# High parts of the weights on GpSimd, wz and wh planes in turn in every own group, and part 0's attention between the last planes

## The chip, the cores and the metric

The kernel runs on the 8 cores of one Trainium2 chip, each with its own slice of the tokens and no exchange between them. The metric is the device time in microseconds (us) of the slowest core. The engines are called PE (TensorE), ACT (ScalarE), DVE (VectorE), POOL (GpSimd) and SP (SyncE, which issues most transfers). PSUM is used as eight banks of 512 f32 columns.

## What is computed

```
mod = silu(c) @ wmod -> sa, ca, ga, sb, cb, gb        # gates kept at least 0.25 in size
h = layernorm(x) * (1 + ca) + sa
xin, skip = silu(h@W1 + b1), silu(h@W2 + b2)          # 128 -> 512
z = sigmoid(xin@Wz + bz); b = z * (xin@Wh + bh)       # 512 -> 512
s[t] = (1 - z[t]) * s[t-1] + b[t]                     # scan over the sequence
x = x + ga * ((skip + s)@Wo + bo)
h = layernorm(x) * (1 + cb) + sb
g = (layernorm(h)*ln_g + ln_b) @ attn_w + attn_b + h
y = gelu(g@w1[e] + b1[e]) @ w2[e] + b2[e]             # one expert per block of 256 tokens
x = x + gb * gelu(y@next_w + next_b)
```

There are 4 sequences of 1024 tokens of width 128, and outputs are f32.

## The kernel before

Two cores share a sequence. Each gets eight tiles of 128 tokens: four *front* tiles, from which only the state of the scan is wanted (for the first half of a sequence they are zeros and the state is dropped), and four *own* tiles, whose output it makes. Feature planes of 128 lie on partitions and tokens along columns, so the width of 512 is J = 4 planes.

Most products are made in f16 with a correction: a value v is split into a high part hi = f16(v) and a low part lo = f16(v - hi), and `product` (L870) adds w_hi·v_hi, w_lo·v_hi and w_hi·v_lo in one PSUM bank. A plane of wz or wh is four such triples, twelve matmuls. Every weight thus needs a scaled high part and then, on DVE, a low part (`split_lo`, L529). Before the change POOL makes the high parts of w1 and wz (`split_hi`, L297), ACT those of w2, wh, up0, up1 and wo (L378, L382, L489).

There is no planner in the kernel: each engine has its program written out by hand, runs it strictly in that order, and waits on counting semaphores in front of an instruction. The order of the calls at the end of each engine's block therefore is the schedule.

The stages on PE are: the transposes of the normalised tiles (`transpose_n1`), W1 on the front tokens (`front_planes_high/low`), wz on the front tokens input plane by input plane into banks 4 to 7 (`gate_front(i)`: eight matmuls with xin_hi, then four with xin_lo), W1 and W2 on the own tokens (`own_planes`, `skip_planes`), wh on the front tokens (`hidden_front`). Then the own tokens come in three *groups* of 256, 128 and 128 columns, GROUPS 1, 2 and 3, which are *parts* 0, 1 and 2: `gate_plane(grp, j)` and `hidden_plane(grp, j)` for four j each. ACT turns a gate plane into z and a (L422, L424), DVE makes b from z and the hidden plane (`driven`, L591), scans (`scanned`, L602) and adds the skip (`summed`, L628), ACT takes its high part (`mixed_high`, L433), POOL its low part (`mixed_low`, L316), and `output_block(p, j)` multiplies by Wo. DVE then adds the residual and normalises twice with POOL's `rsqrt` between (`residual1` to `modulated2`, `stats3` to `variance3`), PE turns h2 (`turn_h2`), multiplies by the attention weights (`attention`), turns back (`attention_turn`), expands (`expand_high/low`), and contracts with the weights w2·next_w that `fold` made. `keep_busy` are matmuls with zeros.

Before the change a group's four gate planes come ahead of its four hidden planes; output block 0 stands between hidden planes 1 and 2 of group 2; part 0's `turn_h2` and `attention` stand behind the last plane. On DVE the four own tiles are normalised (`normalised1`, L571) and `turned1_full` (L577) makes the f32 copy from which xm_lo is taken.

## Time and profile before

| | us |
|---|---|
| median of 3 runs | 82.73 (82.62 to 82.81) |
| the profiled execution's own time | 82.41 |
| its span on the slowest core, first to last instruction | 80.9 |
| spans of the eight cores | 79.2 to 80.9 |
| busy: PE, DVE, ACT, POOL | 73.7, 56.3, 46.4, 23.2 |

Busy times overlap. The chain of work that ended last is 82% PE. The granted clock is 1.000 on the slowest core (core 1), whose trace is read throughout. What lies outside the span, 1.5 us, is the launch and the end of the program.

### The profile page before, as it was taken

To read this page: it belongs to the slowest core of one execution; us is meant where nothing else is said; L and a number is where in the kernel's file an instruction comes from. 1 tells how busy PE (TensorE), PEld (TensorE's weight loads), DVE (VectorE), ACT (ScalarE), POOL (GpSimd) and SP (SyncE) were. 2 spreads that over 40 slices of the span, in tenths; PEclk is the share of its full clock that TensorE was granted. 3 is DMA by queue.
4 is the path that set the end of the run, shared out by engine and by line. 5 is a ranking of instruction groups with operands and counts; after the bars stand their busy time and mean duration, and the time that the engine had idled before them with its cause. 6 is when DMAs were issued, how large, how long until landed. Compare 5 with 4: busy or idle time off the path is not lost.

```text
span 80.9 us, 2040 instructions; the slowest of 8 cores (79.2 to 80.9 us)
## 1 busy us (share of the span) xinstructions
PE 73.7 (91%) x602; PEld 51.3 (63%) x602; DVE 56.3 (70%) x159; ACT 46.4 (57%) x104; POOL 23.2 (29%) x41
## 2 busy tenths in 40 slices
PE   0999459999999999999999999999999999989950
PEld 0363324446464444454468898999999999669940
DVE  2077773979969987019999908998899998752330
ACT  3312226996330899999954740378357812884940
POOL 5015363950300000992000000335426602740000
PEclk9999999999999999999999999999999999999999
DMA  0747899987541000000000000000000000000022
GB/s 0 227 122 161 225 366 326 253 262 173 202 188 44 0 0 4 0 0 0 0 8 0 0 0 0 0 4 8 0 0 12 0 0 0 0 12 0 4 69 61
DMA packets 3035, 5.52 MB, mean 68 GB/s; under 512 B 336, under 2 KB 976, under 8 KB 3024
## 3 DMA queue, kind: packets, MB, share of 16 engines
q1 hardware_dynamic: 2880, 5.33, 22.7%
q8 instruction: 5, 0.08, 0.4%
q10 hardware_dynamic: 144, 0.07, 0.3%
q14 instruction: 6, 0.05, 0.2%
HBM read 5.13 MB, written 0.26 MB: 67 GB/s over the span
## 4 chain that ended last, share of the span: by engine, by line
PE 82%; DMA 8%; DVE 2%; issue 2%; ACT 1%; SPq 1%; POOL 1%; DVEq 0%; ACTq 0%; POOLq 0%
PE bank L872 15%; PE bank L873 15%; PE bank L876 15%; PE bank L938 9%; DMA w_raw<-w 8%; PE bank L1085 5%; PE bank L942 4%; PE bank L1071 2%; PE bank L1004 2%; PE bank L1032 2%; PE bank L1001 1%; PE bank L1057 1%; PE bank L905 1%; PE bank L1065 1%; PE bank L1058 1%
## 5 line engine op out<-in xcount | busy, mean ns | idle before, releaser
L876 PE MATMUL bank<-xin_lo,wh_hi 128*128 128x128 f16 (+2 forms) x64 | 15.9, 272 | 0.0
L872 PE MATMUL bank<-xin_hi,wh_hi 128*128 128x128 f16 (+2 forms) x64 | 15.9, 272 | 0.0
L873 PE MATMUL bank<-xin_hi,wh_lo 128*128 128x128 f16 (+2 forms) x64 | 15.9, 272 | 0.0
L599 DVE SCALAR_TENSOR_TENSOR bb<-bank,bh,z 128x128 f32<-128x128 f32 (+2 forms) x16 | 7.4, 465 | 6.2 <-ACT z L422 4.2
L307 POOL TENSOR_TENSOR rstd<-var_eps,minus_half 128x2 f32<-128x2 f32 (+1 forms) x10 | 6.6, 661 | 12.9 <-DVE var_eps L553 12.9
L422 ACT ACTIVATE z<-bank,lead_sb 128x128 f32<-128x128 f32 (+2 forms) x16 | 7.5, 472 | 4.3 <-PE bank L876 4.2
L872 PE MATMUL bank<-xin_hi,wz_hi 128*128 128x128 f16 (+1 forms) x48 | 9.8, 237 | 0.0
L876 PE MATMUL bank<-xin_lo,wz_hi 128*128 128x128 f16 (+1 forms) x48 | 9.8, 237 | 0.0
L873 PE MATMUL bank<-xin_hi,wz_lo 128*128 128x128 f16 (+1 forms) x48 | 9.8, 237 | 0.0
L319 POOL TENSOR_TENSOR s_lo<-wh_raw,s_hi 128x256 f16<-128x256 f32 (+1 forms) x7 | 4.4, 622 | 18.2 <-ACT s_hi L435 18.2
L313 POOL TENSOR_TENSOR xin_lo<-hs,xin_hi 128x512 f16<-128x512 f32 x4 | 4.5, 1158 | 11.6 <-ACT xin_hi L412 11.6
L881 PE MATMUL bank<-zeros 128*128 128x512 f16 x14 | 6.1, 581 | 1.9 <-DVE zeros L742 1.9
L876 PEld LDWEIGHTS bank<-xin_lo,wh_hi 128*128 128x128 f16 x64 | 6.3, 98 | 2.1
L424 ACT ACTIVATE a<-bank,minus_bz 128x128 f32<-128x128 f32 (+2 forms) x16 | 7.6, 473 | 0.0
L873 PEld LDWEIGHTS bank<-xin_hi,wh_lo 128*128 128x128 f16 x64 | 6.3, 98 | 2.0
L872 PEld LDWEIGHTS bank<-xin_hi,wh_hi 128*128 128x128 f16 x64 | 6.3, 98 | 2.0
L435 ACT ACTIVATE s_hi<-wh_raw 128x256 f16<-128x256 f32 (+1 forms) x8 | 2.9, 363 | 6.4 <-DVE wh_raw L625 6.4
L938 PE MATMUL bank<-xin_hi,wz_hi 128*128 128x512 f16 x16 | 6.1, 379 | 0.0
L938 PE MATMUL bank<-xin_hi,wz_lo 128*128 128x512 f16 x16 | 6.1, 379 | 0.0
L617 DVE TENSOR_TENSOR_SCAN hs<-a,bb 128x512 f32<-128x512 f32 x4 | 4.9, 1225 | 0.7 <-DVE bb L599 0.7
L625 DVE SCALAR_TENSOR_TENSOR wh_raw<-hs,skip 128x128 f32<-128x128 f32 (+1 forms) x12 | 4.8, 410 | 0.3 <-DVE hs L617 0.2
L389 ACT ACTIVATE xm_hi<-bank,shift,scale 128x256 f16<-128x256 f32 (+1 forms) x3 | 1.9, 635 | 5.4 <-PE bank L886 5.4
(140 smaller groups left out, 178.2 us busy)
## 6 DMA issues: line engine op xcount, KB each, us to landing
wz_raw<-wz SPq DMA_DIRECT2D x4, 256.0 KB, 7.3
wh_raw<-wh SPq DMA_DIRECT2D x2, 512.0 KB, 10.0
w_raw<-w SPq DMA_DIRECT2D x2, 256.0 KB, 6.6
up_raw<-up SPq DMA_DIRECT2D x2, 256.0 KB, 13.1
dn_raw<-dn SPq DMA_DIRECT2D x2, 256.0 KB, 12.9
mid_sb<-mid SPq DMA_DIRECT2D x1, 384.0 KB, 8.7
lead_sb<-lead SPq DMA_DIRECT2D x1, 271.5 KB, 3.3
lead_sb<-own SPq DMA_DIRECT2D x1, 256.0 KB, 7.0
```

The source lines that it names most:

```text
L307: nc.gpsimd.tensor_tensor(rstd[n][:, at], var_eps[n][:, at], minus_half[:, 0:len(tiles)], ALU.pow).then_inc(s_rstd[n], 1)
L313: nc.gpsimd.tensor_tensor(xin_lo[:, j, N:], xin_plane(1, j), xin_hi[:, j, N:], ALU.subtract).then_inc(s_xin_lo1, 1)
L422: nc.scalar.activation(z[:, j, at], gate_bank(grp, j), ACT.Sigmoid, scale=UNSCALE, bias=cols[:, C_BZ + j:C_BZ + j + 1]).then_inc(s_z, 1)
L424: nc.scalar.activation(a[:, j, at], gate_bank(grp, j), ACT.Sigmoid, scale=-UNSCALE, bias=minus_bz[:, j:j + 1]).then_inc(s_a, 1)
L599: nc.vector.scalar_tensor_tensor(out=bb[:, j, at], in0=hidden_bank(grp, j), scalar=bh64[:, j:j + 1], in1=z[:, j, at], op0=ALU.add, op1=ALU ...
L617: nc.vector.tensor_tensor_scan(hs[:, j, GROUPS[grp]], a[:, j, at], bb[:, j, at], state, ALU.mult, ALU.add).then_inc(s_scan, 1)
L625: nc.vector.scalar_tensor_tensor(out=out[:, j, part_cols(p)], in0=hs[:, j, GROUPS[p + 1]], scalar=UNSCALE, in1=skip[:, j, part_cols(p)], o ...
L872: nc.tensor.matmul(psum, w_hi[n][:, block, w_cols], v_hi, start=first, stop=False)
L873: nc.tensor.matmul(psum, w_lo[n][:, block, w_cols], v_hi, start=False, stop=False)
L876: return nc.tensor.matmul(psum, w_hi[n][:, block, w_cols], v_lo, start=False, stop=final)
L881: nc.tensor.matmul(psum[:], zeros[:, 0:P], zeros[:], start=True, stop=True)
L938: nc.tensor.matmul(bank[4 + j][:], w["wz"][:, i, plane(j)], xin_hi[:, i, 0:N], start=i == 0 and w is w_hi, stop=False)
```

## The change

POOL takes over the high parts of w2, wh, up0, up1 and wo, and the normalisation of the four own tiles, which now are one set (X_SETS has three sets in place of four). ACT takes over `turned1_full` for the front tokens; for the own tokens it stays on DVE. In PE's program both front transposes come ahead of W1; `front_planes_low` and `own_planes` run all w_lo or high products of the four planes before the first product with xm_lo; `gate_front` is cut into a high and a low half, of which plane 2's low half comes behind the own transposes and plane 3 moves behind `skip_planes`. In all three own groups gate and hidden planes alternate, with two banks for each kind; output block 0 comes behind hidden plane 0 of group 2; `turn_h2(0)` and `attention(0)` stand behind hidden planes 1 and 2 of group 3; `next_bias_product` moves into `hidden_front`. Behind the last plane the order of both small parts is new, on PE as on ACT and DVE. The transfers and SP's program are as before. Indents are cut by eight columns here.

```diff
@@ -68,7 +68,7 @@
 WMOD_ORDER = (0, 1, 3, 4, 2, 5)
-X_SETS = (range(0, 2), range(2, 4), range(4, 6), range(6, 8))
+X_SETS = (range(0, 2), range(2, 4), range(4, 8))
 TURNS = (range(0, 2), range(2, 4), range(4, 8))
...
 folded_bank = (bank[5], bank[7])
 next_bank = (bank[1], bank[5], bank[1])
...
+    return (bank[4 + j % 2] if grp else bank[4 + j])[:, 0:GROUPS[grp].stop - GROUPS[grp].start]
 def hidden_bank(grp, j):
-    return (bank[j] if grp == 0 else bank[6 + j % 2] if grp == 1 else bank[4 + j]
-            )[:, 0:GROUPS[grp].stop - GROUPS[grp].start]
+    return (bank[6 + j % 2] if grp else bank[j])[:, 0:GROUPS[grp].stop - GROUPS[grp].start]
 block = ctx.enter_context(nc.Block())
...
@@ -300,6 +299,16 @@
             nc.gpsimd.tensor_scalar(w_hi[n][:, i], raw[n][:, i], WSCALE, 1.0, ALU.mult, ALU.mult
                                     ).then_inc(s_w_hi[n], 1)
+    def split_hi_whole(n, source=None):
+        nc.gpsimd.tensor_scalar(w_hi[n][:], (source or raw[n])[:], WSCALE, 1.0, ALU.mult, ALU.mult).then_inc(s_w_hi[n], 1)
...
+    def normalised1(k):
+        pool.wait_ge(s_rstd[1], k + 1)
+        for i in X_SETS[k]:
+            nc.gpsimd.tensor_scalar(n1[:, i], x_all[:, i], mean_var[1][:, i, 0:1], rstd[1][:, i:i + 1],
+                                    ALU.subtract, ALU.mult).then_inc(s_n1, 1)
     def rsqrt(n, k, tiles):
...
+    split_hi("wz", range(1))
     pool.wait_ge(s_ones, 1)
     pool.wait_ge(s_silu_c, 1)
     broadcast(silu_wide, silu_c[:], s_wide)
     pool.wait_ge(s_lead_in, 16)
     broadcast(lb_wide, cols[:, C_LB:C_LB + 1], s_lb_wide)
+    split_hi("wz", range(1, 3))
     rsqrt(1, 2, X_SETS[2])
-    rsqrt(1, 3, X_SETS[3])
+    normalised1(2)
+    pool.wait_ge(s_raw["w2"][0], 16)
+    split_hi_whole("w2")
+    split_hi("wz", range(3, J))
+    for i in range(J):
+        pool.wait_ge(s_raw["wh"][i // 2], 16)
+        nc.gpsimd.tensor_scalar(w_hi["wh"][:, i], raw["wh"][:, i], WSCALE, 1.0, ALU.mult, ALU.mult
+                                ).then_inc(s_w_hi["wh"], 1)
     own_low()
-    for j in range(2):
+    for n in ("up0", "up1"):
+        pool.wait_ge(s_raw[n][0], 16)
+        split_hi_whole(n)
+    pool.wait_ge(s_wo_gated, 1)
+    split_hi_whole("wo", wo_gated)
+    for j in range(J):
         mixed_low(0, j)
-    for j in range(2, 4):
-        mixed_low(0, j)
+    rsqrt(2, 0, PARTS[0])
     mixed_low(1, 0)
...
-        act.wait_ge(s_raw[n][0], 16)
-        nc.scalar.activation(w_hi[n][:], raw[n][:], ACT.Copy, scale=WSCALE).then_inc(s_w_hi[n], 1)
...
+    def turned1_full(k):
+        act.wait_ge(s_n1T_psum, k + 1)
+        nc.scalar.activation(xm[:, turn_cols(k)], turned1_bank[k], ACT.Identity, scale=scale1[:],
+                             bias=shift1[:]).then_inc(s_xm, 1)
...
         turned1_high(k)
+        turned1_full(k)
     front_planes()
-    split_hi("w2")
-    hidden_weight_high()
     turned1_high(2)
     own_planes()
     skip_planes()
     own_high()
     load_table(ACT.Sigmoid)
     gate_planes(0)
-    for n in ("up0", "up1"):
-        split_hi(n)
-    act.wait_ge(s_wo_gated, 1)
-    nc.scalar.activation(w_hi["wo"][:], wo_gated[:], ACT.Copy, scale=WSCALE).then_inc(s_w_hi["wo"], 1)
-    gate_planes(1)
+    gate_planes(1, range(2))
     mixed_high(0, 0)
+    gate_planes(1, (2,))
     mixed_high(0, 1)
+    gate_planes(1, (3,))
+    mixed_high(0, 2)
     gate_planes(2, (0,))
-    mixed_high(0, 2)
+    mixed_high(0, 3)
     gate_planes(2, range(1, 3))
-    mixed_high(0, 3)
+    mixed_high(1, 0)
     gate_planes(2, (3,))
-    for j in range(2):
-        mixed_high(1, j)
-    gate_planes(3, range(2))
+    mixed_high(1, 1)
+    gate_planes(3, (0,))
     mixed_high(1, 2)
+    gate_planes(3, (1,))
+    mixed_high(1, 3)
     gate_planes(3, (2,))
-    mixed_high(1, 3)
+    turned2(0)
     gate_planes(3, (3,))
     load_table(ACT.Gelu)
-    turned2(0)
     folded_weight(0)
     attended_high(0)
     turned2(1)
     folded_weight(1)
+    turned2(2)
     last_residual1()
     expanded(0, range(2))
-    turned2(2)
-    expanded(0, (2,))
     attended_high(1)
-    expanded(0, (3,))
-    expanded(1, (0,))
+    expanded(0, range(2, J))
     attended_high(2)
-    expanded(1, range(1, 4))
+    expanded(1)
+    expanded(2)
     next_gelu(0)
-    expanded(2)
     next_gelu(1)
     next_gelu(2)
...
+        dve.wait_ge(s_xm_hi, k + 1)
         dve.wait_ge(s_xm, k + 1)
...
     scanned(0, 0)
+    next_bias_column()
     dve.wait_ge(s_wa_mean, 1)
     nc.vector.tensor_tensor(raw["wa"][:, 0], raw["wa"][:, 0], bank[3][:, 0:D], ALU.subtract).then_inc(s_wa_ready, 1)
     for j in range(1, J):
         driven(0, j)
         scanned(0, j)
-    for n in ("up0", "up1"):
-        split_lo(n)
-    split_lo("wo", wo_gated)
+        if j == 1:
+            split_lo("up0")
+        elif j == 2:
+            split_lo("up1")
     dve.wait_ge(s_scan, J)
...
         driven(1, j)
-        if j in (1, 2):
+        if j == 0:
+            split_lo("wo", wo_gated)
+        else:
             summed(0, j - 1)
-        if j < J - 1:
-            scanned(1, j)
-    dve.wait_ge(s_rows, 2)
-    dve.wait_ge(s_xg, PT)
-    summed(0, 2)
-    scanned(1, 3)
-    summed(0, 3)
+        scanned(1, j)
+    summed(0, J - 1)
     driven(2, 0)
     scanned(2, 0)
-    driven(2, 1)
     summed(1, 0)
-    scanned(2, 1)
-    summed(1, 1)
     residual1(0)
     stats2(0)
+    driven(2, 1)
+    moments2(0)
+    scanned(2, 1)
+    variance2(0)
+    summed(1, 1)
+    centred2(0)
     driven(2, 2)
-    moments2(0)
+    scanned(2, 2)
+    modulated2(0)
+    summed(1, 2)
     driven(2, 3)
-    scanned(2, 2)
-    variance2(0)
-    centred2(0)
-    summed(1, 2)
+    stats3(0)
     scanned(2, 3)
-    modulated2(0)
+    moments3(0)
     summed(1, 3)
-    stats3(0)
-    mixed_low(1, 1)
-    moments3(0)
-    driven(3, 0)
     variance3(0)
-    scanned(3, 0)
-    driven(3, 1)
-    summed(2, 0)
-    scanned(3, 1)
-    driven(3, 2)
-    summed(2, 1)
-    driven(3, 3)
-    for j in range(2, 4):
+    for j in range(J):
+        driven(3, j)
         scanned(3, j)
+        summed(2, j)
+    attended(0)
     residual1(1)
-    for j in range(2, 4):
-        summed(2, j)
     stats2(1)
     moments2(1)
     variance2(1)
+    stats2(2)
     centred2(1)
-    next_bias_column()
-    attended(0)
-    stats2(2)
+    moments2(2)
+    variance2(2)
     modulated2(1)
-    moments2(2)
+    centred2(2)
+    modulated2(2)
     stats3(1)
-    variance2(2)
-    centred2(2)
+    stats3(2)
     moments3(1)
+    moments3(2)
+    variance3(1)
+    variance3(2)
     attended_low(0)
-    variance3(1)
-    modulated2(2)
-    stats3(2)
     attended(1)
-    moments3(2)
-    variance3(2)
+    attended(2)
...
+        pe.wait_ge(s_xm_lo, 2)
+        for j in range(J):
             nc.tensor.matmul(bank[j][:], w_hi["w1"][:, 0, plane(j)], xm_lo[:, at], start=False, stop=True
                              ).then_inc(s_xin_psum, 1)
     def own_planes():
         free = ((s_xin, 1), (s_ab, 1), (s_rows, 1), (s_xm, 3))
-        pe.wait_ge(s_ab, 1)
         pe.wait_ge(s_xm_hi, 3)
         for j in range(J):
             pe.wait_ge(*free[j])
-            product(bank[j][:], "w1", 0, plane(j), xm_hi[:, N:], xm_lo[:, N:], True, True,
-                    low=(s_xm_lo, 3)).then_inc(s_xin_psum, 1)
+            for w in (w_hi, w_lo):
+                nc.tensor.matmul(bank[j][:], w["w1"][:, 0, plane(j)], xm_hi[:, N:], start=w is w_hi, stop=False)
+        pe.wait_ge(s_xm_lo, 3)
+        for j in range(J):
+            nc.tensor.matmul(bank[j][:], w_hi["w1"][:, 0, plane(j)], xm_lo[:, N:], start=False, stop=True
+                             ).then_inc(s_xin_psum, 1)
     def skip_planes():
         pe.wait_ge(s_w_lo["w2"], 1)
...
@@ -937,6 +934,8 @@
             for w in (w_hi, w_lo):
                 nc.tensor.matmul(bank[4 + j][:], w["wz"][:, i, plane(j)], xin_hi[:, i, 0:N],
                                  start=i == 0 and w is w_hi, stop=False)
...
@@ -950,6 +949,7 @@
             if j == 2:
                 mean_of_attention()
...
     def gate_plane(grp, j):
-        if grp == 1:
-            pe.wait_ge(s_a, J + j - 1)
-            if j == 0:
-                pe.wait_ge(s_xin_lo1, J)
-        elif grp == 2:
-            if j < 2:
-                pe.wait_ge(s_a, 2 * J)
-            else:
-                pe.wait_ge(s_b, J + j + 1)
-        else:
-            pe.wait_ge(s_b, J * (grp - 1) + j + 1)
+        pe.wait_ge(s_a, J * grp + j - 1)
+        if grp == 1 and j == 0:
+            pe.wait_ge(s_xin_lo1, J)
         for i in range(J):
             mm = product(gate_bank(grp, j), "wz", i, plane(j), xin_hi[:, i, GROUPS[grp]], xin_lo[:, i, GROUPS[grp]],
                          i == 0, i == J - 1)
...
             pe.wait_ge(s_a, J)
-        elif grp == 1:
-            pe.wait_ge(s_b, J + j - 1)
         else:
-            pe.wait_ge(s_a, J * grp + j + 1)
+            pe.wait_ge(s_b, J * grp + j - 1)
         for i in range(J):
...
             pe.wait_ge(s_up[p], j + 1)
             mm = nc.tensor.matmul(down_bank[p][:, 0:width(p)], folded[expert(p)][:, j], up[:, j, part_cols(p)],
                                   start=j == 0, stop=j == J - 1)
...
     front_planes_high(0)
-    transpose_n1(1)
-    keep_busy(bank[6], 2)
+    keep_busy(bank[6], 1)
     front_planes_high(1)
     front_planes_low()
-    gate_front(0)
-    gate_front(1)
+    for i in range(2):
+        gate_front_high(i)
+        gate_front_low(i)
     modulation_rows()
     shift_through_attention()
-    gate_front(2)
+    gate_front_high(2)
     pe.wait_ge(s_xin, J)
     transpose_n1(2)
-    gate_front(3)
+    gate_front_low(2)
     own_planes()
     skip_planes()
+    gate_front_high(3)
+    gate_front_low(3)
     hidden_front()
     for j in range(J):
         gate_plane(1, j)
-    for j in range(J):
         hidden_plane(1, j)
     for j in range(J):
         gate_plane(2, j)
-    for j in range(2):
         hidden_plane(2, j)
-    for j in range(J):
-        output_block(0, j)
-    for j in range(2, 4):
-        hidden_plane(2, j)
+        if j == 0:
+            for i in range(J):
+                output_block(0, i)
     for j in range(J):
         gate_plane(3, j)
-    for j in range(J):
         hidden_plane(3, j)
+        if j == 1:
+            turn_h2(0)
+        elif j == 2:
+            attention(0)
     for j in range(J):
         output_block(1, j)
-    turn_h2(0)
-    next_bias_product()
     residual_start()
+    for j in range(J):
+        output_block(2, j)
     for e in range(POSTS):
         pe.wait_ge(s_raw[f"dn{e}"][0], 16)
     pe.wait_ge(s_raw["wn"][0], 16)
-    for j in range(2):
-        output_block(2, j)
-    pe.wait_ge(s_b, J * LAST + J + 2)
-    fold(0, range(1))
-    attention(0)
-    fold(0, range(1, 2))
-    for j in range(2, 4):
-        output_block(2, j)
-    fold(0, range(2, J))
-    pe.wait_ge(s_b, J * LAST + 2 * J)
-    fold(1, range(2))
+    pe.wait_ge(s_a, J * (LAST + 2))
+    fold(0, range(J))
     attention_turn(0)
-    fold(1, range(2, 3))
+    pe.wait_ge(s_b, J * (LAST + 2))
+    fold(1, range(J))
     turn_h2(1)
-    fold(1, range(3, J))
     expand_high(0, 0)
     expand_low(0, 0)
     attention(1)
+    turn_h2(2)
     expand_high(0, 1)
     expand_low(0, 1)
-    turn_h2(2)
+    attention(2)
     attention_turn(1)
-    attention(2)
     contract(0, range(1))
     expand_high(1, 0)
     expand_low(1, 0)
     expand_high(1, 1)
     expand_low(1, 1)
+    attention_turn(2)
     contract(0, range(1, 2))
-    attention_turn(2)
-    turn_x1(0)
-    contract(0, range(2, J))
     expand_high(2, 0)
     expand_low(2, 0)
     expand_high(2, 1)
     expand_low(2, 1)
+    contract(0, range(2, J - 1))
+    turn_x1(0)
+    contract(0, range(J - 1, J))
     contract(1, range(J - 1))
     turn_x1(1)
     contract(1, range(J - 1, J))
...
```

## Rows read from the trace of the kernel before

**Rows 1.** The page, part 2: busy tenths of TensorE in 40 slices.

```profile
PE   0999459999999999999999999999999999989950
```

**Rows 2.** Timeline of the head, all engines: start us, duration us, engine, line, operation, idle before.

```profile
7.51 0.60 DVE L574 TENSOR_SCALAR n<-lead_sb,mean_var,rstd 128x128 f32<-128x128 f32 x2 [0.40 <-POOL rstd L307]
...
9.15 0.60 PE L895 MATMUL bank<-xm_hi,w_hi 128*128 128x256 f16 x4 [1.04 <-POOL w_hi L300]
...
10.06 0.56 ACT L389 ACTIVATE xm_hi<-bank,shift,scale 128x256 f16<-128x256 f32 x1 [1.57 <-PE bank L886]
...
12.31 0.38 PE L905 MATMUL bank<-xm_lo,w_hi 128*128 128x512 f16 x1 [0.73 <-DVE xm_lo L585]
...
12.78 0.69 ACT L396 ACTIVATE xin_hi<-bank,lead_sb 128x512 f16<-128x512 f32 x1 [2.16 <-PE bank L905]
```

**Rows 3.** The chain that ended last, in order of time: start us, us, work.

```profile
13.98 1.73 PE bank L938 x8
```

**Rows 4.** Groups by form, POOL and DVE: busy us, mean ns, idle before.

```profile
L300 POOL TENSOR_SCALAR wz_hi<-wz_raw 128x512 f16<-128x512 f32 x4 | 2.4, 617 | 3.4 <-DMA wz_raw<-wz 3.4
L333 POOL TENSOR_SCALAR silu_wide<-ones,silu_c 128x128 f32<-128x128 f32 x1 | 1.3, 1318 | 0.0
L333 POOL TENSOR_SCALAR lb_wide<-ones,lead_sb 128x128 f32<-128x128 f32 x1 | 0.8, 790 | 0.0
L574 DVE TENSOR_SCALAR n<-lead_sb,mean_var,rstd 128x128 f32<-128x128 f32 x8 | 2.4, 344 | 0.4 <-POOL rstd L307 0.4
```

**Rows 5.** Timeline of the own tokens' start, DVE, PE and ACT.

```profile
16.45 0.47 DVE L542 BATCH_NORM_STATS2 stats<-lead_sb 128x6 f32<-128x128 f32 x2
...
22.68 0.60 PE L886 MATMUL bank<-ident,n 128*128 128x128 f32 x4
...
23.38 0.78 ACT L389 ACTIVATE xm_hi<-bank,shift,scale 128x512 f16<-128x512 f32 x1 [2.48 <-PE bank L886]
...
26.61 2.63 ACT L401 ACTIVATE hs<-bank,lead_sb 128x512 f32<-128x512 f32 x4 [2.46 <-PE bank L876]
```

**Rows 6.** Timeline from the first group's hidden planes to output block 0, all engines.

```profile
47.91 0.27 PE L876 MATMUL bank<-xin_lo,wh_hi 128*128 128x256 f16 x1
...
48.43 0.48 DVE L599 SCALAR_TENSOR_TENSOR bb<-bank,bh,z 128x256 f32<-128x256 f32 x1 [1.93 <-PE bank L876]
...
52.81 0.45 DVE L599 SCALAR_TENSOR_TENSOR bb<-bank,bh,z 128x256 f32<-128x256 f32 x1
...
54.67 0.76 DVE L625 SCALAR_TENSOR_TENSOR wh_raw<-hs,skip 128x256 f32<-128x256 f32 x1 [0.18 <-DVE hs L617]
...
55.52 0.42 ACT L435 ACTIVATE s_hi<-wh_raw 128x256 f16<-128x256 f32 x1 [0.16 <-DVE wh_raw L625]
...
56.09 0.89 POOL L319 TENSOR_TENSOR s_lo<-wh_raw,s_hi 128x256 f16<-128x256 f32 x1 [0.94 <-ACT s_hi L435]
...
57.19 0.28 PE L1008 MATMUL bank<-wo_hi,s_lo 128*128 128x128 f16 x2
```

**Rows 7.** Timeline of the last group's gate planes and part 0's attention.

```profile
59.26 0.22 PE L876 MATMUL bank<-xin_lo,wz_hi 128*128 128x128 f16 x1
...
59.58 0.37 ACT L422 ACTIVATE z<-bank,lead_sb 128x128 f32<-128x128 f32 x1 [1.25 <-PE bank L876]
...
65.16 0.38 ACT L439 ACTIVATE h2T<-bank 128x256 f32<-128x256 f32 x1 [0.74 <-PE bank L1024]
```

**Rows 8.** Timeline of the tail, PE and DVE.

```profile
64.00 0.22 PE L1004 MATMUL bank<-wo_hi,s_hi 128*128 128x128 f16 x1
...
66.00 0.27 DVE L633 SCALAR_TENSOR_TENSOR x<-bank,xg 128x128 f32<-128x128 f32 x1
...
69.50 0.39 DVE L686 SCALAR_TENSOR_TENSOR xa_lo<-bank,xa_hi 128x256 f16<-128x256 f32 x1
...
70.03 0.38 PE L1065 MATMUL bank<-xa_lo,up_hi 128*128 128x256 f16 x2
...
77.60 0.39 PE L1085 MATMUL bank<-xin,folded 128*128 128x128 f32 x2
```

67 lines of the change are left out of this document (23 added, 44 removed).

## The prediction

> **What bounds the kernel now.** I read the page's slices first, then PE's timeline, then the timelines of the other engines around PE's few gaps. The slices show PE full from about 12 us to 75 us [rows 1]. In that stretch a pause of PE is a loss of the same length, since nothing behind it is idle enough to give it back, and a faster helper engine brings nothing. Room is only in the head, where PE waits for xm_lo until 12.31 us and ACT for the first plane until 12.78 [rows 2], and in the last few us. The change leaves PE's matmuls as they are (the fourteen keep-busy ones included) and reorders them. So its time is the old one, less what the head gives, plus every wait that the new order opens in the full stretch.
>
> All times below are on the clock of the profiled execution (82.41 us). Positions in the new schedule are walked forward from starts and durations of rows. A 512-column matmul goes by 1.73 / 8 = 0.216 us [rows 3], so a high half of gate_front costs 1.73, a low half 0.86; own_planes, skip_planes and a column of twelve at that width 2.6; a 256-column plane half of that, 1.31; a 128-column plane 0.67.
>
> **The head, up to gate_front_high(2): a gain.** ACT took xm_hi(1) at 10.06, since the second transposes stood behind W1's first product, which waits for w1_hi until 9.15, though n1 was there at 8.11 [rows 2]. With the transposes ahead, ACT makes xm_hi(0), xm(0), xm_hi(1), xm(1) back to back, the last ready at 9.9; DVE's xm_lo(1) ends about 10.5; PE has W1's high products done at 10.25, the four w_lo products at 11.1, and starts the xm_lo ones there in place of 12.31. ACT starts xin_hi(0) 0.47 later, as in rows 2: 11.6, 1.2 us earlier. gate_front_high(0) starts at 12.4 (wz_lo(0) and xin_hi(0) are both ready about 12.2). From there three high halves, two low halves and the modulation rows (1.1) follow with nothing late: 12.4 + 5.2 + 1.7 + 1.1 = 20.4 us.
>
> **The own tiles on POOL: the head's gain is eaten.** All eight tiles' n1 must be there before the transposes, at 22.68 before [rows 5]. Now DVE does the statistics of four tiles at once, behind front_low(1), from about 15.1; two tiles took until 17.5 from 16.45 [rows 5], so four take 1.7 and the variance stands at 16.8. POOL's rsqrt on four columns ends about 18.2. Then POOL makes four n1. The trace has no such instruction on POOL; it subtracts and multiplies by two per-partition columns. DVE took 344 ns; POOL's nearest rows, one f32 tile times one column, took 790 and 1318 ns, and a constant scale of four times the elements 617 ns [rows 4]. I take 0.8 to 0.85 each (lb_wide's; silu_wide began while DVE held a two-input instruction): 3.3 us, ready at 21.5. The ends are 344 ns (ready at 19.6) and 1318 ns (23.5). PE, at 20.4, waits 1.1 us; the transposes end near 21.95.
>
> Behind them the cover is thinner. Before, gate_front(3), 2.6 us, lay between the transposes and own_planes, and hid ACT's xm_hi (23.38 to 24.16, then DVE's full and low copies [rows 5]). Now only the low half of plane 2 (0.86) does; own_planes can start 1.2 us behind the transposes: 0.35 us lost. Because its xm_lo products come at the end, ACT's first own plane is ready late for skip_planes, which waits for its bank: 0.45 us lost. So own_planes 23.15 to 25.75, skip_planes 26.2 to 28.8, gate_front(3) to 31.4, where hidden_front starts in place of 30.88: the sum of this part is **+0.5 us**. POOL's other new work (w2, wz(3) and four wh high parts at 617 ns each, 3.7 us) ends near 25.5 and DVE's low parts near 28.5, ahead of use. ACT, relieved of five 0.65 us copies there and of three later, was not the bound: its chain of own planes, skip planes, high parts and table load runs 26.61 plus 8.7 either way, and z is early enough for group 1. Worth nothing.
>
> **Output block 0: the largest wait.** With planes in turn, group 1 ends with hidden plane 3 at the same place as before. But block 0 now stands only one gate and one hidden plane of group 2 behind it (1.34 us), its last product with s_lo(0,3) another 1.2 us later, 2.55 us in all. What that product waits for starts with the hidden plane. DVE starts b about 0.42 us behind a plane's last matmul (nominal end 48.01, start 48.43 [rows 6]). From the start of that instruction the sequence on DVE, ACT and POOL is the one of before: driven(1,3) at 52.81, then summed, scan, summed at 54.67, s_hi at 55.52, s_lo from 56.09 to 56.98 [rows 6]. That is 4.17 us, and with the hand-overs 4.7. Before, PE came to that product at 57.19, 0.2 us after it was ready, because six planes stood between; and DVE was late by its backlog. Now 4.7 less 2.55 is 2.1; DVE's backlog is gone and its copies may contend less with POOL (0.64 and 0.76 us may become 0.45), so I take **+1.8**, with 1.2 and 2.1 as ends.
>
> Elsewhere in the groups alternation costs nothing: a plane pair takes 2.62 us at 256 columns and 1.34 at 128, DVE needs 1.7 and 1.1 for it, and every bank is asked for two planes later.
>
> **Attention between the last planes.** turn_h2(0), next bias and attention(0) are 0.82 us of PE work moved forward, neither won nor lost. attention(0) needs h2T(0), which ACT makes behind gate plane (3,2): ACT's z starts 0.27 us behind such a plane (59.31, 59.58), a 0.26 later, turned2 again 0.25 later with 0.38 duration [rows 7], then the hand-over: 1.27 us. Only hidden plane (3,2), 0.67 us, lies beside it. **+0.6**, ends 0.4 and 0.8.
>
> **Tail.** Before, PE went from output block 1 at 64.00 to expand_low(0,0) at 70.03, 6.0 us with 0.82 of moved work; so the new PE is there 5.2 us behind its start of block 1. xa_lo(0) ended at 69.89, just ahead of it [rows 8]. Now DVE does attended_low(0) only behind all of both small parts' second and third normalisations. Its last summed lies 1.5 us behind the last hidden plane. Between that and attended_low(0) are 19 instructions; from residual1(1) at 66.00 to 69.50 it did sixteen, 0.22 each [rows 8]: 4.2 us, plus 0.4 for the two waits on POOL's rsqrt, and 0.4 for itself: 6.5, at PE 6.65. **+1.45**, ends 0.9 and 1.8. Behind this point PE had 7.8 us to its last nominal end (70.03 to 77.82 [rows 8]). Both small parts come sooner one after the other, but xa_hi(1) and xa_hi(2) each sit behind expanded halves on ACT, and expand_high(2) directly behind attention_turn(2), with no contraction between to cover ACT and DVE: **+0.35**, ends -0.3 and 0.7.
>
> **Sum.** 0.5 + 1.8 + 0.6 + 1.45 + 0.35 = 4.7 us. 82.41 + 4.7 = 87.1 by the profiled execution's time; the median of the runs stands 0.32 above it, so 87.4. The waits are counted singly, and where an early one gives DVE time the next shrinks a little: I say **87.2**.
>
> **Rivals.** First: POOL's n1 costs what DVE's did, 0.34 us. n1 is ready at 19.6, PE does not wait, hidden_front starts at 30.3 and the time is 1.1 lower than the forecast: 86.1. For it speaks that a constant scale of 512 columns took 617 ns; against it the 790 of a quarter as many with a column [rows 4]. In the Trainium skill, GPSIMD Engine Reference, section Engine selection, one-input elementwise work on GpSimd is said to be roughly at line rate; by that rule this rival holds, and 790 ns for 128 elements does not agree with it. Chance 0.17.
>
> Second: it costs 1.3 us each as silu_wide did; n1 at 23.5, 2 us more: 89.2. Chance 0.08.
>
> Third: half of the waits are covered, because DVE, ACT and POOL, with no backlog and less contention, hand over faster than in the rows of before (driven to s_lo in 3.2 us rather than 4.17, xa_lo at 5.8): 84.6. Chance 0.14.
>
> Fourth, the other side: the hand-overs inside the full stretch fit behind PE's work wholly, since the planes in turn let DVE finish each plane within the group; s_lo(0,3) would have to land within 2.55 us of the plane's last matmul, xa_lo within 5.2 of block 1. Then only the head counts; with n1 by 20.4 hidden_front starts 0.6 earlier: 82.1. It decides from the point where all new waits together stay under 0.6 us. For it: PE was never held by these chains before. Against it: the 4.17 us of rows 6 is a dependent chain, not a backlog. Chance 0.09.
>
> The forecast itself, 86.3 to 88.4, has 0.52. The range for 8 in 10 reaches from the third rival to the second: 84.2 to 89.2. About 0.2% (0.17 us) is what a measurement of this kernel tells from no change: slower has 0.89 (all but the fourth and a remainder), within it 0.03, faster 0.08.
>
> **What would show it.** PE's timeline after: xin_hi(0) on ACT near 11.6 and not 12.8; a PE gap ahead of the last own transpose released by POOL's n1 (durations there settle the first two rivals); gaps of a few tenths ahead of own_planes and skip_planes; hidden_front near 31.4; a gap over 1 us at output block 0's s_lo products, released by POOL; 0.6 ahead of attention(0), by ACT; over 1 us ahead of expand_low(0,0), by DVE. The prediction is wrong if PE's row of slices stays as full from 20 us on as in rows 1, or if the waits are in places not named here.

## The result: 90.87 us, slower by 9.6%

The changed kernel takes 90.87 us (median of four runs, 90.04 to 92.06) against 82.68 us (82.47 to 82.81) for the kernel before, run beside it: a ratio of 1.096, with a 95% interval of 1.088 to 1.104. The direction was forecast, and so were most of the places of the waits. The size was not: 8.2 us were added, 4.5 to 4.7 were forecast, and the time lies outside the range. The ratios here leave out executions with a die at a lower clock or over 1.5% above the kernel's fastest, while the medians take all, so the two can differ by some tenths of a per cent. The profiled execution took 90.99 us with a span of 89.4, so its trace stands for the median well.

The slices of the changed kernel's slowest core (core 6), to be set beside [rows 1]. Each digit is a fortieth of the span, 2.2 us here.

```profile
span 89.4 us, 2048 instructions; the slowest of 8 cores (86.0 to 89.4 us)
PE 77.8 (87%) x602; PEld 52.2 (58%) x602; DVE 59.9 (67%) x151; ACT 42.2 (47%) x98; POOL 31.3 (35%) x53
...
PE   1994998999788999999999999579997996598970
...
PEclk9999579999999999999999999999999999759999
```

PE still runs 602 instructions. Its full row now has dents: at 22 us (7), at 56 to 60 us (5, 7), at 67 us (7), at 74 to 78 us (6, 5), and near the end (7, where [rows 1] has 5 and 0). And there is something that no slice of before had on its slowest core: the granted clock is down in two stretches, at 9 to 13 us and at 76 to 80 us.

The instructions of PE ahead of which it stood idle, same core (columns: start, duration, engine, line, operation; in brackets the idle time ahead and what ended it):

```profile
14.20 0.38 PE L935 MATMUL bank<-xin_hi,wz_hi 128*128 128x512 f16 x1 [0.28 <-ACT xin_hi L413]
...
23.28 0.30 PE L878 MATMUL bank<-ident,n 128*128 128x128 f32 x1 [0.48 <-POOL n L309]
24.71 0.38 PE L906 MATMUL bank<-xm_hi,w_hi 128*128 128x512 f16 x1 [0.26 <-ACT xm_hi L401]
28.05 0.38 PE L864 MATMUL bank<-xm_hi,w_hi 128*128 128x512 f16 x1 [0.28 <-ACT hs L418]
...
57.28 0.27 PE L998 MATMUL bank<-wo_hi,s_lo 128*128 128x128 f16 x2 [0.43 <-POOL s_lo L328]
58.08 0.27 PE L994 MATMUL bank<-wo_hi,s_hi 128*128 128x128 f16 x2 [0.52 <-ACT s_hi L452]
...
58.95 0.27 PE L998 MATMUL bank<-wo_hi,s_lo 128*128 128x128 f16 x2 [0.49 <-POOL s_lo L328]
...
67.97 0.68 PE L1022 MATMUL bank<-mid_sb,h2T 128*128 128x128 f32 x4 [0.47 <-ACT h2T L456]
...
76.98 0.47 PE L1055 MATMUL bank<-xa_lo,up_hi 128*128 128x256 f16 x2 [1.53 <-DVE xa_lo L698]
```

Each wait that the prediction named is there, with the releaser it named: POOL's n1 ahead of the own transposes, ACT ahead of own_planes and skip_planes, POOL's s_lo in output block 0 (here in three steps: ahead of the low product of plane 2, the first product of plane 3, which ACT's s_hi releases, and the low product of plane 3), ACT's h2T ahead of attention(0), DVE's xa_lo ahead of expand_low(0,0). One wait was not named. Inside own_planes, PE stops 0.3 us for DVE's xm_lo; core 2 of the changed kernel shows it best:

```profile
25.52 1.02 PE L909 MATMUL bank<-xm_lo,w_hi 128*128 128x512 f16 x4 [0.15 <-DVE xm_lo L599]
```

The figure in brackets is shorter than the loss, since matmuls overlap: the products start 0.53 us behind the one before, where 0.22 is their pace.

POOL on the same core, which answers to [rows 4]:

```profile
10.99 1.04 POOL L342 TENSOR_SCALAR silu_wide<-ones,silu_c 128x128 f32<-128x128 f32 x1
12.02 0.36 POOL L342 TENSOR_SCALAR lb_wide<-ones,lead_sb 128x128 f32<-128x128 f32 x1
...
18.45 1.36 POOL L316 TENSOR_TENSOR rstd<-var_eps,minus_half 128x4 f32<-128x4 f32 x1 [4.37 <-DVE var_eps L566]
20.00 3.14 POOL L309 TENSOR_SCALAR n<-lead_sb,mean_var,rstd 128x128 f32<-128x128 f32 x4 [0.19 <-POOL rstd L316]
```

Four n1 in 3.14 us are 785 ns each, against 344 ns on DVE [rows 4]. The lb_wide of the same core took 0.36 us, not the 0.79 of [rows 4].

**Where the 8.2 us are.** Here PE's timeline is cut at seven landmarks, places in PE's program that both kernels have, on all cores of both traces. From hidden_front to expand_low(0,0) the cores of one trace agree to 0.03 us in every stage; they differ in the head, in the stage up to hidden_front and in the last one. So the slowest core and one without a fall of the clock stand here (starts in us; "before 1" is core 1 of the kernel before, from which [rows 1] to [rows 8] come):

```
landmark on PE                 before 1  after 6 | before 2  after 2
gate_front_high(0)               13.82    14.20  |  12.63    12.54
hidden_front                     30.88    33.22  |  29.70    32.01
group 1 (256 columns)            41.46    43.94  |  40.28    42.73
group 2 (128 columns)            51.94    54.42  |  50.76    53.20
output block 1                   64.00    69.83  |  62.82    68.61
expand_low(0, 0)                 70.03    76.98  |  68.86    75.76
last contraction                 77.60    86.17  |  76.42    83.67
```

From gate_front_high(0) to hidden_front it took 17.06 us and takes 19.02 (19.47 on core 2); groups 0 and 1 21.06 and 21.20; group 2 and 3 up to output block 1 12.06 and 15.41; from there to expand_low(0,0) 6.03 and 7.15; the rest 7.57 and 9.19 (7.91 on core 2). So core 6 is later by 0.38 + 1.96 + 0.14 + 3.35 + 1.12 + 1.62 = 8.57 us, core 2 by 7.25. The 1.3 us between them lie in the last stage, and that is the clock. The first landmark of core 6 is late as well, mostly by the clock: from its first xm_hi to its first plane it took 5.22 us, core 2 3.71.

Of the 3.35 us, 0.68 are moved work, turn_h2(0) and attention(0), which took that long at their old place on core 1 of before. The next bias, the third part of the 0.82 that the prediction moved, went into hidden_front, and it is the whole 0.14 us that groups 0 and 1 grew by:

```profile
38.62 0.28 PE L925 MATMUL bank<-lead_sb,mid_sb 128*128 128x2 f32 x2
38.77 0.38 PE L864 MATMUL bank<-xin_hi,wh_hi 128*128 128x512 f16 x1
```

The rest of the 3.35 us is 1.97 in the three waits of output block 0 and 0.7 at attention(0), 0.64 ahead of it and the remainder behind its first matmul.

Clock and engines in five-us stretches of the changed kernel, core 6 (busy us and instructions of each engine, then the granted clock as a share of 2.4 GHz):

```profile
5.00:10.00 5.00, 3.75 (x17) 1.76 (x16) 3.88 (x16) 2.01 (x7) 2.09 (x3) 0.89 0.80 162
10.00:15.00 5.00, 4.72 (x21) 2.27 (x19) 1.80 (x4) 2.17 (x5) 3.20 (x5) 0.77 1.04 369
...
75.00:80.00 5.00, 3.46 (x19) 2.73 (x18) 2.08 (x9) 1.94 (x6) 1.82 (x4) 0.71 0.02 5
```

Cores 3 and 7 show 0.66 in the last stretch, the other five 1.00. (The view counts from the first rise of the clock on: every core begins at half pace, which ends at about 6 us on core 2 and at 11.2 us on core 1, and both are given as 1.00.) The spans are 89.4, 88.4 and 88.0 us on cores 6, 3 and 7. The expand matmuls of this core, before the pause and behind it:

```profile
74.85 0.27 PE L1047 MATMUL bank<-xa_hi,up_hi 128*128 128x256 f16 x1
74.96 0.27 PE L1048 MATMUL bank<-xa_hi,up_lo 128*128 128x256 f16 x1
...
77.98 0.42 PE L1047 MATMUL bank<-xa_hi,up_hi 128*128 128x256 f16 x1
78.20 0.42 PE L1048 MATMUL bank<-xa_hi,up_lo 128*128 128x256 f16 x1
```

A matmul follows the one before it by 0.11 us in the first pair and by 0.22 in the second: PE works at 1.2 GHz where it had 2.4. Between the two pairs it had stood idle for 1.53 us.

### The profile page after: what moved, and what is told of

It is laid out like the page before. It is cut to its first block, busy times and chain, and to the rows that moved or that the text cites. A ratio compares the mean times of both kernels' runs of the same rounds, so it can differ in the third digit from the quotient of the medians.

```text
span 89.4 us, 2048 instructions; the slowest of 8 cores (86.0 to 89.4 us)
## 1 busy us (share of the span) xinstructions
PE 77.8 (87%) x602; PEld 52.2 (58%) x602; DVE 59.9 (67%) x151; ACT 42.2 (47%) x98; POOL 31.3 (35%) x53
## 4 chain that ended last, share of the span: by engine, by line
PE 58%; DVE 14%; issue 9%; POOL 7%; DMA 4%; ACT 4%; DVEq 1%; POOLq 0%; ACTq 0%
PE bank L864 12%; PE bank L868 12%; PE bank L865 12%; PE bank L1073 4%; DMA lead_sb<-lead 4%; POOL rstd L316 3%; POOL n L309 3%; DVE stats L555 2%; DVE mean_var L560 2%; PE bank L935 2%; PE bank L887 2%; PE bank L1022 2%; PE bank L1055 2%; DVE hs L629 1%; DVE xm_lo L599 1%
## 5 line engine op out<-in xcount | busy, mean ns | idle before, releaser
L316 POOL TENSOR_TENSOR rstd<-var_eps,minus_half 128x2 f32<-128x2 f32 (+2 forms) x9 | 6.6, 735 | 18.9 <-DVE var_eps L566 18.9
```

What stands on the lines that cost most here:

```text
L316: nc.gpsimd.tensor_tensor(rstd[n][:, at], var_eps[n][:, at], minus_half[:, 0:len(tiles)], ALU.pow).then_inc(s_rstd[n], 1)
```

## The experiments

Each ran beside the kernel before on the same chip. The changed kernel did not run again beside them, so they are compared with it by their ratios to the kernel before. The first four start from the changed kernel and undo one thing each. A stage is the time between two of the landmarks above.

**1. keep PE busy in the last pause.**

```diff
             expand_high(0, 0)
+            keep_busy(bank[2], 7)
             expand_low(0, 0)
```

> The changed kernel with seven keep-busy matmuls (1.5 us at full clock) in the pause ahead of expand_low(0,0); all else as it is. If the fall of the clock there follows from PE's pause, the granted clock stays at 1.0 on every core in the five us behind it, and the slowest core loses 1.2 us: about 89.7 us, with the cores that never dipped unchanged. Rival: the clock falls for another reason, the dips stay on some cores and the time stays at 90.9 or rises by up to 0.3 us.

89.06 us, ratio 1.0773 [1.070, 1.085], against 1.096 of the changed kernel. The pause is filled and ends where it did; what changes is behind it. Core 7 of this kernel, PE and then the stretch:

```profile
74.33 1.67 PE L873 MATMUL bank<-zeros 128*128 128x512 f16 x7
76.02 0.38 PE L1055 MATMUL bank<-xa_lo,up_hi 128*128 128x256 f16 x2
```

```profile
75.00:80.00 5.00, 4.95 (x36) 3.00 (x34) 1.81 (x8) 2.44 (x9) 1.16 (x3) 1.00 0.02 5
```

The stage from block 1 to expand_low(0,0) is 7.14 as in the changed kernel. The stage behind it is 7.85 to 7.88 on all eight cores, with the clock at 1.00, so on the three cores the fall cost 1.2 to 1.3 us. One profile could be luck, with three of eight cores. But the mean clock of each core is on record for every execution: it is under 0.99 in 13 of 32 cases (four executions of eight cores) of the changed kernel and in 2 of 32 here. Experiment 2, which takes the pause away in another manner, has 3 of 32; experiments 4 and 9, which leave it, have 11 and 12 of 32. The kernel before, which has no such pause, has 14 of 136 beside experiment 5. So the pause brings the fall.

**2. take the pause away instead.**

```diff
             variance2(2)
             modulated2(1)
+            attended_low(0)
             centred2(2)
 ...
             variance3(2)
-            attended_low(0)
             attended(1)
```

> The changed kernel with one DVE instruction moved: attended_low(0) stands right behind modulated2(1), not behind all statistics of both small parts. If the pause of PE ahead of expand_low(0,0) (1.53 us) is a matter of DVE's order, it shrinks to 0.3 us or less and the end comes 1.2 us or more earlier; if the half clock seen behind it on three of eight cores (1.3 us each) follows from that pause, it is gone too and the time falls to about 88.2 us. Rival: the tail is bound by the normalisations of the small parts, the pause comes back ahead of attention(1) or expand_high(1), and the time stays within 0.5 us of 90.9.

88.95 us, with 82.58 for the kernel before beside it. expand_low(0,0) comes 5.44 us behind block 1 in place of 7.14, and no core's clock falls there. But the stage behind grows from 7.91 to 8.91, with new waits (core 2):

```profile
76.52 0.30 PE L1032 MATMUL bank<-ident,xa 128*128 128x128 f32 x1 [0.52 <-DVE xa L691]
...
79.28 0.22 PE L1047 MATMUL bank<-xa_hi,up_hi 128*128 128x128 f16 x1 [0.39 <-ACT xa_hi L460]
```

The wait was 1.5 us; taking it away won 0.7 and the clock. What is behind it waits for the same DVE chain.

**3. output block 0 one plane pair later.**

```diff
-                if j == 0:
+                if j == 1:
                     for i in range(J):
                         output_block(0, i)
```

> The changed kernel with output block 0 one pair of planes later, behind hidden plane 1 of group 2. If its three gaps come from s_hi(0,3) and s_lo(0,3) being made behind it, 1.34 us more cover takes 1.3 of the 2.0 us away: 89.5 us. Rival: residual1(0) and the normalisation behind it then come later on DVE and turn_h2(0) or hidden plane (2,3) waits instead: 90.9 or more.

89.22 us, ratio 1.0815 [1.076, 1.087]. Group 2 to block 1 went from 15.41 to 14.50: 0.9 of the 1.3 us that the pair covers. Four cores had the clock down in the tail here (the last stage 9.0 to 9.1 us), as the long pause is still there.

**4. n1 of the own tiles back on DVE.**

```diff
             rsqrt(1, 2, X_SETS[2])
-            normalised1(2)
 ...
-            for j in range(2, J):
-                front_low(j)
+            front_low(2)
+            normalised1(2)
+            front_low(3)
```

> The changed kernel with the four own tiles normalised on DVE (344 ns each) between front_low(2) and front_low(3), not on POOL (785 ns each). n1 is then ready near 21 us, ahead of the own transposes at 22.2, so the 0.5 to 1.1 us pause there goes and the time is 0.8 to 1.1 lower, 89.9 us. Rival: POOL's rsqrt of 1.36 us holds DVE and front_low(3) comes late, or own_planes waits for ACT as long as before, and less than 0.4 us is won.

88.67 us, ratio 1.0669 [1.059, 1.075]. The own transposes are done 8.43 us behind gate_front_high(0) on core 2 in place of 9.65, and hidden_front comes 17.9 behind it instead of 19.5. Over the cores it is 17.9 to 18.3, for 19.0 to 19.5: 1.1 us less on the mean. On core 2, 1.2 of the 1.5 us are the wait for n1. The other 0.3 are the wait for xm_lo, which took DVE 1.12 us beside POOL's wh high parts and takes 0.69 now that they come earlier. The later stages are 0.2 us shorter in all. That makes 1.3 us on the mean, and the spans of the cores without a fall agree roughly (85.2 us for 86.8 over four executions each); by the ratios 2.4 us were won, and what the rest is isn't shown.

**5. only the head, on the kernel before.** The transposes of n1 ahead of W1's first product, xm on ACT, the four w_lo products first. Of the edit, PE's order of calls:

```diff
             transpose_n1(0)
             keep_busy(bank[0], 1)
+            transpose_n1(1)
+            keep_busy(bank[0], 1)
             front_planes_high(0)
-            transpose_n1(1)
-            keep_busy(bank[6], 2)
+            keep_busy(bank[6], 1)
             front_planes_high(1)
```

> The kernel before with the front of the head alone changed: both front transposes ahead of W1, xm made on ACT, the w_lo products of the four planes ahead of those with xm_lo. The prediction read a gain of 1.2 us from core 1, whose w1_hi came latest; on six other cores of both traces the first gate product came only 0.0 to 0.6 us sooner after the arrival of the leading tiles. By that the time is 0.2 to 0.6 us under the kernel before; by the prediction's own reading it is 1.2 us under it, 81.4. Rival: with W1's first product now behind the second transposes, cores with early weights lose, and there is no gain.

82.26 us (twelve runs) against 82.22 for the kernel before: no gain in the medians, where the ratio, 0.9949 [0.991, 0.999], says 0.4 us. Over all executions the spans of the cores whose clock did not fall are 79.5 us on the mean, for 80.0 before. So the edit gives a core about 0.5 us, and whether the slowest of eight cores, the one that counts, keeps it stays open. The 1.2 us of the prediction aren't in it. ACT's rows of core 2 say why, the kernel before first and then this one:

```profile
7.60 0.56 ACT L389 ACTIVATE xm_hi<-bank,shift,scale 128x256 f16<-128x256 f32 x1 [1.08 <-PE bank L886]
9.22 0.56 ACT L389 ACTIVATE xm_hi<-bank,shift,scale 128x256 f16<-128x256 f32 x1 [1.06 <-PE bank L886]
11.60 0.69 ACT L396 ACTIVATE xin_hi<-bank,lead_sb 128x512 f16<-128x512 f32 x1 [1.81 <-PE bank L905]
```

```profile
7.84 0.56 ACT L389 ACTIVATE xm_hi<-bank,shift,scale 128x256 f16<-128x256 f32 x1 [1.30 <-PE bank L888]
8.30 0.56 ACT L478 ACTIVATE xm<-bank,shift,scale 128x256 f32<-128x256 f32 x1
8.75 0.56 ACT L389 ACTIVATE xm_hi<-bank,shift,scale 128x256 f16<-128x256 f32 x1
...
11.47 0.69 ACT L396 ACTIVATE xin_hi<-bank,lead_sb 128x512 f16<-128x512 f32 x1 [1.70 <-PE bank L907]
```

From the first xm_hi to the first plane it was 4.00 us and is 3.63 (3.63 to 4.04 on the seven cores without a fall of the clock). On core 1 of before, from whose rows the gain was read [rows 2], it was 4.86. Six of the eight cores of before have 3.99 to 4.25; only on core 1, whose w1_hi was late, and on core 7, with the clock down in the head, was it longer.

**6. only planes in turn, on the kernel before** (output block 0 behind the third pair of group 2; part 0's attention where it was).

```diff
-            for j in range(J):
-                gate_plane(2, j)
-            for j in range(2):
-                hidden_plane(2, j)
 ...
+            for j in range(J):
+                gate_plane(2, j)
+                hidden_plane(2, j)
+                if j == 2:
+                    for i in range(J):
+                        output_block(0, i)
```

> The kernel before with planes in turn in all three own groups and nothing else: output block 0 behind pair 2 of group 2, with six planes of cover as before, part 0's attention where it was. If only the cover of what follows counts, and not the alternation, PE has no new gap and the time is within 0.3 us of the kernel before. Rival: gate planes in turn hold two banks fewer ahead, PE waits for ACT or DVE at bank reuse, and it is 1 us or more slower.

83.65 us, ratio 1.0139 [1.008, 1.020]. With DVE's order as it was, planes in turn cost 1.1 us. PE and DVE of core 2:

```profile
62.63 0.22 PE L870 MATMUL bank<-xin_hi,wh_hi 128*128 128x128 f16 x1 [0.83 <-DVE bb L598]
```

```profile
60.88 0.34 DVE L660 SCALAR_TENSOR_TENSOR h<-u,rstd,mod_rows 128x128 f32<-128x128 f32 x1
...
61.35 0.48 DVE L542 BATCH_NORM_STATS2 stats<-h 128x6 f32<-128x128 f32 x2
61.74 0.35 DVE L700 TENSOR_TENSOR s_lo<-wh_raw,s_hi 128x128 f16<-128x128 f32 x1
62.02 0.23 DVE L547 BATCH_NORM_AGGREGATE mean_var<-stats 128x2 f32<-128x6 f32 x2
62.17 0.31 DVE L598 SCALAR_TENSOR_TENSOR bb<-bank,bh,z 128x128 f32<-128x128 f32 x1
```

hidden_plane(3,2) needs the bank of hidden_plane(3,0), which DVE's driven(3,0) frees, and DVE has part 0's normalisation ahead of it.

**7. the same with DVE's order changed:** driven(3,0) ahead of modulated2(0), the statistics between the later planes.

```diff
+            driven(3, 0)
             modulated2(0)
             summed(1, 3)
+            scanned(3, 0)
+            mixed_low(1, 1)
+            driven(3, 1)
             stats3(0)
-            mixed_low(1, 1)
+            summed(2, 0)
             moments3(0)
-            driven(3, 0)
-            variance3(0)
 ...
```

> The kernel before with planes in turn, as b_turn, and DVE's program adapted: driven(3,0) ahead of modulated2(0), stats3, moments3 and variance3 of part 0 spread behind driven(3,1) and driven(3,2). b_turn lost 1.2 us, of it 0.83 in one pause of PE ahead of hidden plane (3,2), which waits for driven(3,0) behind the normalisation on DVE. If that order was the whole cost of planes in turn, the time is within 0.3 us of the kernel before. Rival: the pause only moves (to turn_h2(0) or attention(0)), and 0.8 us or more stay.

83.18 us, ratio 1.0109 [1.007, 1.015]. The idle time ahead of the hidden plane shrinks from 0.83 to 0.20 us, the stage from 13.32 to 12.69, still 0.6 above the 12.06 of before. By the starts of core 2's matmuls these 0.6 us are 0.37 at that same wait, now ahead of hidden plane (3,3), and 0.13 each at hidden plane (2,2) and at the last low product of output block 0.

**8. only POOL's high parts, on the kernel before** (w2, wh, both up, wo).

```diff
-            split_hi("w2")
-            hidden_weight_high()
 ...
+            split_whole("w2")
```

> The kernel before with the high parts of w2, wh, up0, up1 and wo made on POOL and nothing else. ACT's chain is free of eight copies, POOL has 5 us more at places where it was idle, and PE waits for none of it: within 0.2 us of the kernel before. Rival: POOL and DVE slow each other where both run (DVE's xg took 4.0 us in the changed kernel and 0.9 before, beside POOL's xin_lo), low parts come late and it costs 0.5 us or more.

82.82 us (82.46 for the kernel before), ratio 1.0057 [1.002, 1.009]: 0.4 to 0.5 us of cost where the prediction said nothing. hidden_front comes 17.06 to 17.65 us behind gate_front_high(0), for 17.06 to 17.27 before, and the front hidden planes lose another 0.1. On core 5 PE waits for DVE's n1, which took 0.60 us for two tiles before and takes twice that beside POOL's high part of w2:

```profile
20.83 1.23 DVE L581 TENSOR_SCALAR n<-lead_sb,mean_var,rstd 128x128 f32<-128x128 f32 x2
22.20 0.30 PE L893 MATMUL bank<-ident,n 128*128 128x128 f32 x1 [0.28 <-DVE n L581]
```

**9. and 10. the own tiles put right, then all waits at once.** Experiment 9 is experiment 4 with gate_front(3) back between the own transposes and own_planes, for which POOL and DVE make their parts of wz(3) earlier. PE's part of the edit:

```diff
             gate_front_low(2)
+            gate_front_high(3)
+            gate_front_low(3)
             own_planes()
             skip_planes()
-            gate_front_high(3)
-            gate_front_low(3)
             hidden_front()
```

> The changed kernel with n1 of the own tiles on DVE and gate_front(3) back between the own transposes and own_planes (POOL and DVE make wz(3)'s parts ahead accordingly). From the first gate product to hidden_front it took 17.1 us before, 19.0 to 19.5 changed, 18.0 to 18.3 with n1 on DVE alone. If thin cover is the rest, it is 17.1 to 17.4 again and the end 2.0 us earlier than in the changed kernel: about 88.7 us. Rival: POOL's and DVE's queues are late for wz(3), and hidden_front comes no earlier than with n1 on DVE alone.

88.74 us, ratio 1.0754 [1.068, 1.083]. The time is the one expected, the mechanism only in part. hidden_front comes 17.9 us behind gate_front_high(0) on six of eight cores. That is 0.3 earlier than most cores had it in experiment 4, but 17.1 to 17.4 was expected. And group 0's hidden planes take 0.45 more, since PE waits there for DVE (on core 2 until 38.89 us). Four n1 on DVE take 2.32 us here, beside POOL's high parts, where DVE alone took 344 ns each [rows 4]:

```profile
18.47 2.32 DVE L585 TENSOR_SCALAR n<-lead_sb,mean_var,rstd 128x128 f32<-128x128 f32 x4 [0.38 <-POOL rstd L316]
```

Experiment 10 adds to 9: output block 0 behind the third pair, driven(2,1) ahead of residual1(0), attention(0) behind output block 1, attended_low(0) as in experiment 2.

```diff
-                elif j == 2:
-                    attention(0)
 ...
             for j in range(J):
                 output_block(1, j)
+            attention(0)
             residual_start()
```

> As c_own, and output block 0 behind pair 2 of group 2 with driven(2,1) ahead of residual1(0) on DVE, attention(0) behind output block 1, attended_low(0) behind modulated2(1). If all the time went into PE's pauses and the clock behind the longest of them, what is left is about 0.8 us of tail: 84.0 us. Rival: with every pause filled the helpers are late elsewhere, and it stays above 85.5.

87.22 us, ratio 1.0581 [1.050, 1.066], so the rival held. The waits at output block 0, attention(0) and expand_low(0,0) are gone from their places, the one ahead of skip_planes is not, and on core 0 PE still waits 0.7 us for n1, which DVE makes now. No clock falls in the tail, nor behind the pause of 1.2 us that is shown below, and the kernel is still 4.8 us slower than before. PE of core 2 waits elsewhere:

```profile
59.76 0.22 PE L863 MATMUL bank<-xin_hi,wh_hi 128*128 128x128 f16 x1 [1.20 <-DVE bb L610]
...
68.01 0.46 PE L990 MATMUL bank<-wo_raw,wh_raw 128*128 128x128 f32 x2 [0.79 <-DVE wh_raw L635]
```

**11. attention(0) alone moved back,** on the changed kernel (the diff of experiment 10).

> The changed kernel with attention(0) behind output block 1 and not behind hidden plane (3,2). If its pause there (0.47 us idle and a slow start behind it, 0.65 in all) is pure loss, the time from group 2 to output block 1 falls from 15.4 to 14.3 us, of which 0.45 is moved work, and the end comes 0.6 us earlier. Rival: attended(0) on DVE then waits for it and delays the small parts by as much: no gain.

90.40 us, ratio 1.1001 [1.095, 1.106]: no gain. Group 2 to block 1 is 1.16 us shorter, of which 0.5 is the moved work, block 1 to expand_low(0,0) 0.78 longer; on a core with the full clock 0.4 us are won in all, and cores 0 and 5, with the clock down in head and tail both, set the time.

**12. the head with the planes in turn** (5 and 7 together), in search of a faster kernel.

> b_head (front of the head changed) and d_turn2 (planes in turn with DVE's order adapted) together. If both steps are independent: 0.4 us under the kernel before, 81.9 us. Rival: planes in turn keep a cost of their own and it is no faster than the kernel before.

83.28 us, ratio 1.0065 [1.002, 1.011]: about the product of 0.9949 and 1.0109, and no gain. None of the kernels here is clearly faster than the one before.

## Why the prediction was right or wrong

Two steps of the prediction failed above all: the head's gain of 1.2 us, which isn't there, and the tail behind the pause, put at 0.35 us without any fall of the clock. Term by term:

- **The head: wrong, by 1.8 us on the slowest core.** The step "starts xin_hi(0) at 11.6, 1.2 us earlier" was read on one core, the slowest, which is the slowest just because its head went badly. Over the eight cores gate_front_high(0) started at 12.87 us on average before and at 12.88 after. Counted from DVE's first statistics, which need the leading tiles, it is 8.62 and 8.31: 0.3 us gained, and the tiles came 0.3 us later. Experiment 5 gives the head 0.5 us on a core. The rest of the 1.8 is core 6, where the clock fell in the head.
- **The clock behind the pause: not in the sum at all, 1.3 us.** The prediction priced the wait ahead of expand_low(0,0) as its own length (1.45 against 1.53 of idle time: right) and the tail behind it as 0.35 (right on the five cores without the fall, 7.91 against 7.57 on core 2). Experiments 1 and 2 show that the pause brings the fall. Why three cores and not all, the runs don't say.
- **The own tiles on POOL: right in mechanism, by luck in price.** The rsqrt on four columns was put at 1.4 us and took 1.36, n1 at 0.8 to 0.85 and took 0.785. But 0.8 was lb_wide's time on core 1, where DVE's two-input xin_lo had begun just ahead of it; so it was on core 7, the other with 0.79. Six of the eight cores of before show 0.37 us for the same instruction:

```profile
15.76 0.77 DVE L589 TENSOR_TENSOR xin_lo<-xin,xin_hi 128x512 f16<-128x512 f32 x1
15.98 0.79 POOL L333 TENSOR_SCALAR lb_wide<-ones,lead_sb 128x128 f32<-128x128 f32 x1
```

```profile
15.72 0.37 POOL L333 TENSOR_SCALAR lb_wide<-ones,lead_sb 128x128 f32<-128x128 f32 x1
```

  The first pair is core 1, the last line core 2. So the prediction saw DVE's part in silu_wide and missed it in lb_wide. With 0.37 the first rival would have looked better than it did. The n1 took 0.785 though DVE stood idle beside most of them (core 6, from 21.2 us), so here it is the instruction's own price. The first rival had the rule of the Trainium skill, GPSIMD Engine Reference, section Engine selection, that one-input elementwise work is roughly at line rate. The 0.37 of lb_wide, with one column, agrees with it; n1 with two, 785 against 344 ns, does not.
- **From gate_front_high(0) to hidden_front: 19.0 forecast, 19.02 measured on core 6, and that too is partly luck.** The five cores whose first gate product came at 12.4 to 12.8, where the forecast had it, took 19.3 to 19.5. They have the wait for xm_lo, 0.3 us, that the prediction left out. Core 6 came 1.8 us later and so waited less for n1: 0.8 us, for 1.2 on core 2 and 1.1 in the forecast.
- **Output block 0 and attention(0): right** in place and nearly in size: 1.97 us for 1.8 and 0.7 for 0.6.
- **xa_lo: right in kind, short by 0.5.** It was put at 6.65 us behind block 1 and took 7.15. The last summed ended 1.7 us behind block 1 and not 1.5, and the 19 instructions with their waits took 4.9 us for 4.6.
- **"Alternation costs nothing": true of the changed kernel's trace, not in general.** The table and the waits above leave nothing for it, since groups 0 and 1 grew by the next bias alone. On the kernel before it costs 1.1 and 0.9 us (experiments 6 and 7), by a wait in group 3. Experiment 10 has such waits for DVE's b again as soon as the pauses ahead of them are gone, so in the changed kernel the longer waits probably hide them; no run tests this alone.
- **"ACT relieved: worth nothing": nearly.** Experiment 8 measures a cost of 0.4 to 0.5 us for POOL's high parts, through DVE, on the kernel before.
- **The third and fourth rivals** held that the hand-overs would be covered or shrink. Apart from the head, and n1's wait on the late core 6, nothing came out smaller than its forecast.

The miss of 3.87 us on the slowest core (8.57 late, 4.7 forecast) is thus 1.8 in the head, 1.3 in the clock of the tail, 0.5 in xa_lo, and 0.3 at output block 0 and attention(0).

The parts are not additive the other way. The separate gains of experiments 1 to 4 (1.096 less each ratio; 88.95 over 82.58 for experiment 2) are 1.2 to 2.4 us. Experiments 2, 3 and 4 come to 5.2 together, yet experiment 10, which does all three and more, gave 3.1. They share the fall of the clock, and the waits that came in their place are for the same in-order DVE queue (experiment 10's rows).

## What to carry to other kernels

Read a gain in the head on all cores: the slowest core of one execution shows its own bad luck, and the other cores do not gain what is won there. Take an instruction's price from a place where the neighbouring engine is idle, and on several cores: 0.79 us on one core was 0.37 on six others. Where PE is full, price a pause as its length plus what PE's clock costs behind it, here 1.3 us on three cores of eight behind a pause of 1.5 us, and fill such a pause with dummy matmuls if it can't be removed. And before moving a consumer nearer its producer, walk the in-order queue of every engine between them: undoing a single wait gives back less than its length, since the next instruction waits for the same queue.
